# Graph layers on eight cores: the second graph's features loaded and multiplied first, degrees from sums of block pairs

## The chip, the cores and the metric

The kernel runs on all eight cores of one Trainium2 chip. Sixteen graphs are shared out, two per core, and no core talks to another. A core has a matrix engine (PE in the profile, with PEld its weight loads), a vector engine (DVE), a scalar engine (ACT), a general-purpose engine (POOL) and a sync engine (SP), which here only issues transfers. Engines work side by side, each in its own program order, and meet at semaphores. The metric is the device time in microseconds of one execution, that of the slowest core.

## The reference

Per graph: 512 nodes, 256 features, a sparse weighted adjacency `adj` with self-loops. Two residual layers, each followed by a layer norm:

```
Ah  = adj + I;  dh = rsqrt(row sums of Ah)                    # "degrees"
x1  = layernorm(x + relu((dh Ah dh) x kernel + bias))          # layer 0
Xw  = x1 Wv + bv;  s = Xw aw (source and target scores)
T   = adj * exp(leaky_relu(s_j + s_i + ab));  T /= row sums
out = layernorm(x1 + relu(x1 W0 + T x1 W1 + T T x1 W2 + biases))   # layer 1
```

Everything is fp32. The degrees of a graph are needed before its features can be scaled by `dh`, and the scaled features are needed before the product with `Ah` can start.

## The kernel before

A graph's adjacency arrives transposed, as four blocks of 128 rows (`at[g]`, two transfers of two blocks each); the features arrive transposed too (`xt[g]`, two blocks `f`). Each fp32 product is made as three products of split numbers: a high part (`_hi`, rounded to the matrix engine's fast fp32 type) and a low part (`_lo`, the rest); hi·hi, hi·lo and lo·hi are summed in PSUM. So every operand costs two element-wise operations, one to round it (mostly on ACT) and one to subtract (DVE or POOL).

The order of every engine is written out by hand in the code, so nothing is scheduled at run time; each engine goes down its list and stops at the first instruction whose semaphore is not up. SP issues the loads in one list: `xt[0]`, both halves of `at[0]`, `wv_t`, `xt[1]`, `bias0`, both halves of `at[1]`, then the weights of layer 1. The kernel matrix comes on ACT's own queue. All loads are issued before the first one is needed, so they form one long line of bytes.

The stages at the start, which the change touches:

- Ten warm-up matmuls (line 396), then the features of graph 0 times `kern` ("xk", lines 238 to 256): 24 matmuls, the tiles 0 to 2 before and tile 3 after the degrees.
- Degrees of graph 0 (line 272): an all-ones matrix times the four fp32 blocks of `at[0]`; each fp32 matmul shows as two rows. DVE picks the sums off the diagonal (`pick_degrees`, line 652), POOL takes them to the power -0.5 (`root_degrees`, line 937), ACT and DVE scale and split the xk tiles (`high_xkd` line 474, `low_xkd` line 663).
- `aggregate(0, i)`: the product with `Ah`, 12 matmuls per tile of rows, lines 232 to 234. The diagonal blocks with the self-loop (`add_loop`, line 943) have splits of their own (`high_diag`, `low_diag`).
- In the meantime `at[1]` is split (`high_adj` line 464, `low_adj` line 644) and `xt[1]` is split (ACT line 523, POOL line 953). After `aggregate(0, 3)` PE makes the degrees of graph 1 from the split adjacency (lines 278 and 279, eight matmuls), then xk of graph 1 (`xk1`, 24 matmuls), then `aggregate(1, i)`.
- DVE also finishes layer 0 (`make_h0` line 670, `make_r0` line 675, `row_stats`, `moments`, `add_eps`). From there on layer 1 follows, which the change leaves as it is but for three waits.

Two moments are used as marks below: **T**, the start of `aggregate(0, 0)`, and **A**, the start of `aggregate(1, 0)`.

## Time and profile before

| what | value |
|---|---|
| timed runs: median, lowest, highest | 90.17, 87.71, 91.55 us |
| the profiled execution: its own time | 87.04 us |
| the same execution: span of its slowest core (core 2) | 85.3 us |
| spans of the eight cores | 82.8 to 85.3 us |
| busy on core 2: PE, DVE, ACT, POOL | 75.5, 62.2, 46.1, 38.5 us |
| HBM read by core 2 | 4.98 MB |

The time of the execution lies 1.74 us over the longest span, since the span counts from the first to the last instruction. Times in the rows further down are microseconds from the start of a core's span. In a timeline row stand the start, the length, the engine, the line of the code, the operation, output and inputs, the number of merged instructions, and, in brackets, how long the engine idled before it and who ended that. In a windows row each engine's busy time in a stretch is followed by the granted PE clock (1.00 is full, 0.50 half), the share of the DMA engines and the GB/s moved.

### The profile page before, as it was taken

Reading aid. Unit: us, or ns where it says so; the run is one execution under the profiler, and the core shown is the slowest. Engines: PE = TensorE matmul, PEld = TensorE weight load, DVE = VectorE, ACT = ScalarE, POOL = GpSimd, SP = SyncE. Lnnn points to the kernel's source line nnn. Section 1 sums busy time; section 2 is a strip of 40 time slices with the busy share of each in tenths; the row PEclk is TensorE's granted clock in tenths of the full one; section 3 lists DMA queues with packets and bytes.
Section 4 is the critical chain, followed back from the end, with each engine's and each line's share of the span. In section 5 each row is a group of like instructions: output and inputs, shape, how many; then the busy total and the mean of one; then the engine's idle time right before and its main releaser. Section 6 shows DMA issues by size and latency. Waiting matters only on the chain.

```text
span 85.3 us, 1571 instructions; the slowest of 8 cores (82.8 to 85.3 us)
## 1 busy us (share of the span) xinstructions
PE 75.5 (89%) x510; PEld 68.1 (80%) x510; DVE 62.2 (73%) x190; ACT 46.1 (54%) x93; POOL 38.5 (45%) x66
## 2 busy tenths in 40 slices
PE   3973999989999999999799999999999999999400
PEld 2743964989989899999478898889999999999300
DVE  2006936786999790999935849958999979999960
ACT  2405533199045752614699999999947250225220
POOL 4000530529966968945413351030450095966450
PEclk9999569999999999999999999999999999999996
DMA  0899999995000000000000000000000000000642
GB/s 12 208 235 280 192 314 310 285 324 184 3 0 0 4 0 0 0 8 0 0 4 4 0 0 0 8 0 0 0 0 0 0 8 0 4 0 0 246 144 102
DMA packets 3128, 6.13 MB, mean 72 GB/s; under 512 B 432, under 2 KB 1840, under 8 KB 3120
## 3 DMA queue, kind: packets, MB, share of 16 engines
q1 hardware_dynamic: 2832, 5.77, 22.4%
q10 hardware_dynamic: 288, 0.27, 1.7%
q8 instruction: 4, 0.07, 0.4%
q14 instruction: 4, 0.03, 0.1%
HBM read 4.98 MB, written 1.05 MB: 71 GB/s over the span
## 4 chain that ended last, share of the span: by engine, by line
PE 57%; DVE 17%; DMA 8%; issue 7%; ACT 5%; POOL 2%; POOLq 1%; DVEq 0%; ACTq 0%
PE bank L232 16%; PE bank L234 15%; PE bank L233 15%; DMA kern_raw<-in_kern 8%; PE bank L272 5%; DVE r L670 4%; DVE r L675 3%; ACT r_hi L474 2%; DVE m_lo L644 2%; DVE stats L681 2%; PE bank L326 2%; POOL dh L937 2%; PE bank L243 1%; PE bank L253 1%; PE bank L248 1%
## 5 line engine op out<-in xcount | busy, mean ns | idle before, releaser
L232 PE MATMUL bank<-r_hi,m_hi 128*128 128x256 f32 x56 | 16.4, 293 | 0.0
L233 PE MATMUL bank<-r_lo,m_hi 128*128 128x256 f32 x56 | 15.8, 283 | 0.0
L234 PE MATMUL bank<-r_hi,m_lo 128*128 128x256 f32 x56 | 15.8, 283 | 0.0
L972 POOL TENSOR_TENSOR u<-u,bias 128x256 f32<-128x256 f32 x8 | 6.4, 806 | 14.3 <-ACT u L487 14.2
L232 PEld LDWEIGHTS bank<-r_hi,m_hi 128*128 128x128 f32 x56 | 10.7, 191 | 0.2 <-issue 0.2
L958 POOL TENSOR_TENSOR rstd<-var_eps,minus_half 128x1 f32<-128x1 f32 (+1 forms) x12 | 7.3, 608 | 7.8 <-DVE var_eps L689 7.6
L233 PEld LDWEIGHTS bank<-r_lo,m_hi 128*128 128x128 f32 x56 | 10.7, 191 | 0.0
L234 PEld LDWEIGHTS bank<-r_hi,m_lo 128*128 128x128 f32 x56 | 10.7, 191 | 0.0
L232 PE MATMUL bank<-v_hi,m_hi 128*128 128x258 f32 x32 | 9.0, 283 | 0.0
L234 PE MATMUL bank<-v_hi,m_lo 128*128 128x258 f32 x32 | 9.0, 281 | 0.0
L233 PE MATMUL bank<-v_lo,m_hi 128*128 128x256 f32 x32 | 9.0, 280 | 0.0
L943 POOL TENSOR_TENSOR r<-at,ident 128x128 f32<-128x128 f32 x8 | 4.7, 609 | 9.1 <-DMA at<-in_adj_t 9.1
L714 DVE TENSOR_TENSOR at<-at,e_exp 128x512 f32<-128x512 f32 x8 | 5.5, 689 | 3.6 <-ACT e_exp L509 3.6
L644 DVE TENSOR_TENSOR m_lo<-at,m_hi 128x512 fp32r<-128x512 f32 x8 | 6.4, 821 | 2.3 <-ACT m_hi L464 2.3
L527 ACT ACTIVATE y<-r,shift,rstd 128x256 f32<-128x256 f32 x6 | 3.4, 596 | 8.1 <-POOL shift L965 8.1
L681 DVE BATCH_NORM_STATS2 stats<-r 128x6 f32<-128x256 f32 x16 | 6.6, 424 | 0.1
L232 PE MATMUL bank<-w_hi,t_hi 128*128 128x512 f32 x16 | 6.6, 411 | 0.0
L233 PE MATMUL bank<-w_lo,t_hi 128*128 128x512 f32 x16 | 6.3, 397 | 0.0
L234 PE MATMUL bank<-w_hi,t_lo 128*128 128x512 f32 x16 | 6.3, 394 | 0.0
L532 ACT ACTIVATE x<-r,shift,rstd 128x256 f32<-128x256 f32 x8 | 4.4, 594 | 3.6 <-POOL shift L965 3.6
L718 DVE TENSOR_TENSOR m_lo<-at,m_hi 128x512 fp32r<-128x512 f32 x8 | 6.1, 797 | 0.1
L233 PEld LDWEIGHTS bank<-v_lo,m_hi 128*128 128x128 f32 x32 | 6.1, 190 | 0.0
(109 smaller groups left out, 220.3 us busy)
## 6 DMA issues: line engine op xcount, KB each, us to landing
at<-in_adj_t SPq DMA_DIRECT2D x4, 512.0 KB, 11.1
xt<-in_x_t SPq DMA_DIRECT2D x2, 512.0 KB, 8.6
e_leaky<-in_w SPq DMA_DIRECT2D x2, 256.0 KB, 12.3
out<-y SPq DMA_DIRECT2D x1, 512.0 KB, 2.7
out<-y SPq DMA_DIRECT2D x4, 128.0 KB, 2.0
bk_rep<-in_bk SPq DMA_DIRECT2D x1, 384.0 KB, 13.0
kern_raw<-in_kern ACTq DMA_DIRECT2D x1, 256.0 KB, 6.4
e_exp<-in_wv_t SPq DMA_DIRECT2D x1, 256.0 KB, 10.8
```

The costliest lines, as they stand in the source:

```text
L232: pe.matmul(dst[:, 0:r_hi.shape[-1]], l_hi, r_hi, start=(start and n == 0), stop=False)
L233: pe.matmul(dst[:, 0:r_lo.shape[-1]], l_hi, r_lo, start=False, stop=False)
L234: last = pe.matmul(dst[:, 0:r_hi.shape[-1]], l_lo, r_hi, start=False, stop=(stop and n == len(terms) - 1))
L272: last = pe.matmul(bank[DEG_BANK][:, :], ones[:, :], at[0][:, j, :], start=(j == 0), stop=(j == NB - 1))
L532: act.activation(x1[g][:, i, :], r0[g][:, i, :], ACT.Identity, scale=rstd[0][g][:, i:i + 1], bias=shift[0][g][:, i:i + 1]).then_inc(x1_don ...
L644: dve.tensor_tensor(ah_lo[g][:, j, :], at[g][:, j, :], ah_hi[g][:, j, :].bitcast(F32), ALU.subtract)\
L681: dve.bn_stats(stats[layer][g][:, i, :], src[:, i, :]).then_inc(stat_done[layer][g], 1)
L714: dve.tensor_tensor(at[g][:, j, :], at[g][:, j, :], e_exp[:, j, :], ALU.mult).then_inc(s_done[g], 1)
L718: dve.tensor_tensor(s_lo[g][:, j, :], at[g][:, j, :], s_hi[g][:, j, :].bitcast(F32), ALU.subtract)\
L943: pool.tensor_tensor(diag[g][:, j, :], at[g][:, j, rows(j)], ident[:, :], ALU.add)\
L958: pool.tensor_tensor(rstd[layer][g][:, i:i + n], var_eps[layer][g][:, i:i + n], minus_half[:, 0:n], ALU.pow).then_inc(rstd_done[layer][g], n)
L972: pool.tensor_tensor(u10[g][:, i, 1, :], u10[g][:, i, 1, :], bias1[:, :], ALU.add)\
```

## The change

On SP `xt[1]` is loaded second, ahead of both halves of `at[0]`. The xk product of graph 1 moves up from behind `aggregate(0, 3)` to directly behind that of graph 0, ahead of the first degrees; both graphs share the banks 0, 1, 6 and 7, each in its half. Its splits move with it: ACT rounds `xt[1]` ahead of `at[0]`, and DVE, no longer POOL, subtracts.

The degrees come from sums of block pairs: two element-wise additions of 128 x 512, then two fp32 matmuls with the all-ones matrix, in the place of four fp32 matmuls (graph 0) or eight split ones (graph 1). DVE adds the pairs of graph 0 (`sum_pair`), POOL those of graph 1 (`sum_pair1`). The degrees of graph 1 stand on PE behind `aggregate(0, 1)`, and no longer wait for the split.

The split of the diagonal is cut in halves for graph 0 and goes from DVE to POOL; for graph 1 `low_diag` on POOL moves behind `root_degrees(1, ...)`. On DVE `make_h0(0, 2)` and `make_r0(0, 2)` move behind the degrees of graph 1, and `low_xkd(1, ...)` ahead of `make_h0(0, 3)`. On ACT `high_w10` moves behind `high_xkd(1, ...)`.

PE's list around the degrees of graph 0, before (the number behind a name is the graph, `bank` a PSUM bank, `m_hi` and `m_lo` the split adjacency, `t_hi` and `t_lo` the split features):

```order
L253 MATMUL bank6<-kern_lo,t_hi_0 128x256
L272 MATMUL bank4<-at_0,ones 128x512 [waits ld_at0_0,const_done] x2
L272 MATMUL bank4<-at_0,ones 128x512 [waits ld_at0_1,const_done] x2
L243 MATMUL bank7<-kern_hi,t_hi_0 128x256 [waits kern_hi_done,xt_hi_done_0_0]
L292 MATMUL bank2<-ident,xt_0 128x128 [waits const_done]
L302 MATMUL bank5<-vectors,e_exp 128x2 [waits ld_vectors,ld_wv]
L232 MATMUL bank2<-r_hi_0,v2_lo_0 128x256 [waits xkd_lo_done_0,diag_lo_done_0]
```

And now, one row for each kind:

```order
L256 MATMUL bank7<-kern_lo,t_hi_0 128x256
L246 MATMUL bank0<-kern_hi,t_hi_1 128x256 [waits kern_hi_done,xt_hi_done_1_0]
L251 MATMUL bank0<-kern_hi,t_lo_1 128x256 [waits xt_lo_done_1_0]
L256 MATMUL bank0<-kern_lo,t_hi_1 128x256 [waits kern_lo_done]
L267 MATMUL bank4<-u10_0,ones 128x512 [waits pairs_summed_0,const_done] x2
L280 MATMUL bank2<-ident,xt_0 128x128 [waits const_done]
L290 MATMUL bank5<-vectors,e_exp 128x2 [waits ld_vectors,ld_wv]
```

The 24 matmuls of graph 1's features now stand between those of graph 0 and the degrees, and wait for `xt[1]`; the degrees wait for sums, not for the transfers themselves.

POOL's list from the self-loops of graph 0 to the roots of graph 1, before:

```order
L943 TENSOR_TENSOR r1_0<-at_0,ident 128x128 [waits ld_at0_1,const_done] x2
L937 TENSOR_TENSOR dh_0<-deg1_0,minus_half 128x2 [waits deg1_done_0,const_done] x2
L953 TENSOR_TENSOR t_lo_1<-xt_1,t_hi_1 128x512 [waits xt_hi_done_1_0]
L943 TENSOR_TENSOR r1_1<-at_1,ident 128x128 [waits ld_at1_0,const_done] x2
L943 TENSOR_TENSOR r1_1<-at_1,ident 128x128 [waits ld_at1_1,const_done]
L953 TENSOR_TENSOR t_lo_1<-xt_1,t_hi_1 128x512 [waits xt_hi_done_1_1]
L943 TENSOR_TENSOR r1_1<-at_1,ident 128x128 [waits ld_at1_1,const_done]
L948 TENSOR_TENSOR v2_lo_1<-r1_1,v2_lo_1 128x512 [waits diag_hi_done_1]
L937 TENSOR_TENSOR dh_1<-deg1_1,minus_half 128x2 [waits deg1_done_1,const_done] x2
```

And now:

```order
L939 TENSOR_TENSOR r1_0<-at_0,ident 128x128 [waits ld_at0_1,const_done] x2
L933 TENSOR_TENSOR dh_0<-deg1_0,minus_half 128x2 [waits deg1_done_0,const_done] x2
L944 TENSOR_TENSOR v2_lo_0<-r1_0,v2_lo_0 128x256 [waits diag_hi_done_0]
L949 TENSOR_TENSOR u10_1<-at_1 128x512 [waits ld_at1_0]
L939 TENSOR_TENSOR r1_1<-at_1,ident 128x128 [waits ld_at1_0,const_done]
L949 TENSOR_TENSOR u10_1<-at_1 128x512 [waits ld_at1_1]
L939 TENSOR_TENSOR r1_1<-at_1,ident 128x128 [waits ld_at1_0,const_done]
L939 TENSOR_TENSOR r1_1<-at_1,ident 128x128 [waits ld_at1_1,const_done] x2
L933 TENSOR_TENSOR dh_1<-deg1_1,minus_half 128x2 [waits deg1_done_1,const_done] x2
L944 TENSOR_TENSOR v2_lo_1<-r1_1,v2_lo_1 128x512 [waits diag_hi_done_1]
```

The two subtractions of `xt[1]` have given way to the two pair sums (`u10_1`), and the low part of graph 1's diagonal (`v2_lo_1`, 128x512) stands behind the roots `dh_1`, not ahead of them.

The core of the diff:

```diff
-    XK_BANKS = ((0, 1, 6, 7), (6, 6, 7, 7))
+    XK_BANKS = (0, 1, 6, 7)
-    AGG_BANKS = ((2, 3, 0, 1), (4, 2, 3, 0))
-    TURN_BANKS = ((5, 1), (7, 5))
+    AGG_BANKS = ((2, 3, 5, 2), (4, 5, 3, 0))
+    TURN_BANKS = ((2, 1), (7, 5))
...
             load_xt(0)
+            load_xt(1)
             load_at(0)
             sp.dma_start(wv_t_raw, wv_t).then_inc(ld_wv, 16)
-            load_xt(1)
...
+            def degrees(g, h):
+                if g == 1 and h == 0:
+                    pe.wait_ge(deg1_done[0], NB)
+                pe.wait_ge(const_done, 5)
+                pe.wait_ge(pairs_summed[g], h + 1)
+                last = pe.matmul(bank[DEG_BANK][:, :], ones[:, :], pair_sum[g][:, h, :], start=(h == 0),
+                                 stop=(h == NB // 2 - 1))
...
             def aggregate(g, i):
+                pe.wait_ge(diag_lo_done[g], 2 if i < 2 and g == 0 else NB)
...
+            for g in range(GRAPHS):
+                for f in range(FB):
+                    xk_hi_hi(g, f)
+                    xk_lo_hi(g, f)
+                    xk_hi_lo(g, f)
+            degrees(0, 0)
+            degrees(0, 1)
             unturn_x(0, 0)
             unturn_x(0, 1)
             score_weights()
             aggregate(0, 0)
             aggregate(0, 1)
+            degrees(1, 0)
+            degrees(1, 1)
             unturn_x(0, 2)
             aggregate(0, 2)
             unturn_x(0, 3)
             aggregate(0, 3)
-            for j in range(NB):
-                degrees(1, j)
-            for i in range(NB):
-                xk1(i)
...
             def high_xkd(g, i):
-                act.wait_ge(xk_done[g], i + 1 if g == 0 else 2 * (i // 2) + 2)
+                act.wait_ge(xk_done[1], i + 1)
...
+            high_xt(1, 0)
+            high_xt(1, 1)
+            high_adj(0, 0)
+            high_adj(0, 1)
+            high_diag(0, 0, 2)
+            high_adj(0, 2)
+            high_adj(0, 3)
+            for i in range(NB):
+                high_xkd(0, i)
+            high_diag(0, 2, 2)
...
+            def sum_pair(h):
+                dve.wait_ge(ld_at[0][h], 16)
+                dve.tensor_tensor(pair_sum[0][:, h, :], at[0][:, 2 * h, :], at[0][:, 2 * h + 1, :], ALU.add)\
+                   .then_inc(pairs_summed[0], 1)
...
+            low_xt(1, 0)
+            low_xt(1, 1)
+            sum_pair(0)
+            low_adj(0, 0)
+            low_adj(0, 1)
+            sum_pair(1)
+            low_adj(0, 2)
             pick_degrees(0)
-            low_diag(0)
+            low_adj(0, 3)
...
-            make_h0(0, 2)
-            make_r0(0, 2)
             moments(0, 0, 0)
             moments(0, 0, 1)
             add_eps(0, 0, 0, 2)
             pick_degrees(1)
+            make_h0(0, 2)
+            make_r0(0, 2)
+            for i in range(NB):
+                low_xkd(1, i)
             make_h0(0, 3)
             make_r0(0, 3)
-            for i in range(NB):
-                low_xkd(1, i)
...
+            def sum_pair1(h):
+                pool.wait_ge(ld_at[1][h], 16)
+                pool.tensor_tensor(pair_sum[1][:, h, :], at[1][:, 2 * h, :], at[1][:, 2 * h + 1, :], ALU.add)\
+                    .then_inc(pairs_summed[1], 1)
...
             root_degrees(1, 0)
             root_degrees(1, 2)
+            low_diag(1, 0, NB)
```

## Rows read from the trace of the kernel before

**Rows 1.** Span and mean granted PE clock, two of the eight cores.

```profile
core 1: 85.1 us, clock 0.973
core 2: 85.3 us, clock 0.972
```

**Rows 2.** Busy time by stretch, core 2; the 0.50 is the granted clock.

```profile
9.00:12.00 3.00, 3.00 (x13) 2.48 (x13) 2.17 (x4) 0.89 (x3) 1.01 (x2) 0.50 0.95 242
...
43.00:80.00 37.00, 36.91 (x270) 34.70 (x268) 30.68 (x91) 25.18 (x52) 14.10 (x22) 1.00 0.03 11
```

**Rows 3.** Timeline of core 2 while loading: ACT, then PE.

```profile
11.95 1.15 ACT L464 ACTIVATE m_hi<-at 128x512 fp32r<-128x512 f32 x2 [2.11 <-DMA at<-in_adj_t]
...
10.50 0.84 PE L253 MATMUL bank<-kern_lo,t_hi 128*128 128x256 f32 x3
11.14 4.12 PE L272 MATMUL bank<-at,ones 128*128 128x512 f32 x8
```

**Rows 4.** Timeline of core 2 from the degrees to T: DVE, ACT, PE.

```profile
15.29 0.29 DVE L652 CUSTOM_DVE_ANT_0 deg_terms<-bank,ident 128x128 f32<-128x128 f32 x1 [1.22 <-PE bank L272]
...
16.79 1.56 ACT L474 ACTIVATE r_hi<-bank,dh 128x256 fp32r<-128x256 f32 x4 [3.17 <-POOL dh L937]
...
17.92 0.36 PE L232 MATMUL bank<-r_hi,v_lo 128*128 128x256 f32 x1 [0.29 <-DVE r_lo L663]
```

**Rows 5.** Timeline of core 2's DVE between T and A.

```profile
19.94 0.86 DVE L644 TENSOR_TENSOR m_lo<-at,m_hi 128x512 fp32r<-128x512 f32 x1 [0.86 <-ACT m_hi L464]
...
25.39 0.47 DVE L670 SCALAR_TENSOR_TENSOR r<-bank,dh,bias 128x256 f32<-128x256 f32 x1
...
26.23 0.24 DVE L685 BATCH_NORM_AGGREGATE mean_var<-stats 128x2 f32<-128x6 f32 x2
...
26.72 0.29 DVE L652 CUSTOM_DVE_ANT_0 deg_terms<-bank,ident 128x128 f32<-128x128 f32 x1
```

**Rows 6.** Timeline of core 2: PE behind `aggregate(0, 3)`, then A.

```profile
24.25 0.40 PE L278 MATMUL bank<-m_hi,ones_r 128*128 128x512 f32 x1
...
26.15 0.28 PE L232 MATMUL bank<-kern_hi,t_hi 128*128 128x256 f32 x1
...
28.96 0.60 PE L292 MATMUL bank<-ident,xt 128*128 128x128 f32 x4
29.70 0.35 PE L232 MATMUL bank<-r_hi,v_lo 128*128 128x256 f32 x1
...
31.49 0.28 PE L232 MATMUL bank<-r_hi,m_hi 128*128 128x256 f32 x1
```

**Rows 7.** Timeline of core 2's POOL between T and A.

```profile
20.21 1.75 POOL L943 TENSOR_TENSOR r<-at,ident 128x128 f32<-128x128 f32 x3
21.92 1.74 POOL L953 TENSOR_TENSOR t_lo<-xt,t_hi 128x512 fp32r<-128x512 f32 x1
...
25.27 1.35 POOL L948 TENSOR_TENSOR v_lo<-r,v_lo 128x512 fp32r<-128x512 f32 x1 [0.74 <-ACT v_lo L468]
27.40 1.36 POOL L937 TENSOR_TENSOR dh<-deg,minus_half 128x2 f32<-128x2 f32 x2 [0.78 <-DVE deg L652]
```

**Rows 8.** Core 1: SP's issues; time to landing of both `xt`, and of `wv_t`.

```profile
2.10 1.15 SPq L208 DMA_DIRECT2D e_exp<-in_wv_t  x1
3.29 1.05 SPq L200 DMA_DIRECT2D xt<-in_x_t  x1
...
DMA to landing us min/median/max: 6.1/9.2/12.3
...
e_exp<-in_wv_t SPq DMA_DIRECT2D x1, 256.0 KB, 12.1
```

**Rows 9.** Timeline of core 1: T.

```profile
17.82 0.36 PE L232 MATMUL bank<-r_hi,v_lo 128*128 128x256 f32 x1 [0.29 <-DVE r_lo L663]
```

**Rows 10.** Timeline of core 0: the last two blocks of the degrees.

```profile
12.03 1.95 PE L272 MATMUL bank<-at,ones 128*128 128x512 f32 x4 [1.10 <-DMA at<-in_adj_t]
```

**Rows 11.** Timeline of core 6: all four blocks of the degrees.

```profile
10.90 3.67 PE L272 MATMUL bank<-at,ones 128*128 128x512 f32 x8 [2.77 <-DMA at<-in_adj_t]
```

More of the change, by code:

```diff
@@ L103, in blocks @@
             return tensor[:, b:b + 2, :].rearrange("p b n -> p (b n)").rearrange("p (i q) -> p i q", q=P)
+        pair_sum = [u10[g][:, :, :, :].rearrange("p b k f -> p (b k f)").rearrange("p (h n) -> p h n", n=N)
+                    for g in range(GRAPHS)]
         diag = [blocks(r1[g], 0) for g in range(GRAPHS)]
@@ L236, in three_passes, with xk_hi_hi @@
                 return last
-            def xk0_hi_hi(f, tiles):
-                pe.wait_ge(xt_hi_done[0][f], 1)
+            def xk_hi_hi(g, f):
+                pe.wait_ge(xt_hi_done[g][f], 1)
                 pe.wait_ge(kern_hi_done, f + 1)
-                for i in tiles:
-                    pe.matmul(xk_ps(0, i), xt_hi[0][:, f, rows(i)], kern_hi[:, f, :], start=(f == 0), stop=False)
-            def xk0_lo_hi(f, tiles):
-                pe.wait_ge(xt_lo_done[0], f + 1)
-                for i in tiles:
-                    pe.matmul(xk_ps(0, i), xt_lo[0][:, f, rows(i)], kern_hi[:, f, :], start=False, stop=False)
@@ L250, in xk0_hi_lo, with xk_lo_hi, xk_hi_lo @@
-            def xk0_hi_lo(f, tiles):
+                for i in range(NB):
+                    pe.matmul(xk_ps(g, i), xt_hi[g][:, f, rows(i)], kern_hi[:, f, :], start=(f == 0), stop=False)
+            def xk_lo_hi(g, f):
+                pe.wait_ge(xt_lo_done[g][f], 1)
+                for i in range(NB):
+                    pe.matmul(xk_ps(g, i), xt_lo[g][:, f, rows(i)], kern_hi[:, f, :], start=False, stop=False)
+            def xk_hi_lo(g, f):
                 pe.wait_ge(kern_lo_done, f + 1)
-                for i in tiles:
-                    last = pe.matmul(xk_ps(0, i), xt_hi[0][:, f, rows(i)], kern_lo[:, f, :], start=False,
+                for i in range(NB):
+                    last = pe.matmul(xk_ps(g, i), xt_hi[g][:, f, rows(i)], kern_lo[:, f, :], start=False,
@@ L254, in xk0_hi_lo @@
                                      stop=(f == FB - 1))
                     if f == FB - 1:
-                        last.then_inc(xk_done[0], 1)
-            def xk1(i):
-                pe.wait_ge(xkd_lo_done[0], 3 + i // 2)
-                pe.wait_ge(xt_lo_done[1], FB)
-                three_passes(xk_ps(1, i), [(xt_hi[1][:, f, rows(i)], xt_lo[1][:, f, rows(i)], kern_hi[:, f, :],
-                                            kern_lo[:, f, :]) for f in range(FB)]).then_inc(xk_done[1], 1)
-            def degrees(g, j):
-                if g == 1 and j == 0:
+                        last.then_inc(xk_done[g], 1)
@@ L417, in _ @@
             aggregate(0, 3)
-            for j in range(NB):
-                degrees(1, j)
-            for i in range(NB):
-                xk1(i)
             unturn_x(1, 0)
@@ L808, in _ @@
             pick_degrees(1)
+            make_h0(0, 2)
+            make_r0(0, 2)
+            for i in range(NB):
+                low_xkd(1, i)
             make_h0(0, 3)
             make_r0(0, 3)
-            for i in range(NB):
-                low_xkd(1, i)
             row_stats(0, 0, 2)
@@ L1008, in _ @@
             set_constants()
-            for j in range(NB):
-                add_loop(0, j)
+            add_loop(0, 0)
+            add_loop(0, 1)
+            low_diag(0, 0, 2)
+            add_loop(0, 2)
+            add_loop(0, 3)
             root_degrees(0, 0)
             root_degrees(0, 2)
-            low_xt1(0)
+            low_diag(0, 2, 2)
+            sum_pair1(0)
             add_loop(1, 0)
-            add_loop(1, 1)
-            add_loop(1, 2)
-            low_xt1(1)
-            add_loop(1, 3)
-            low_diag(1)
+            sum_pair1(1)
+            for j in range(1, NB):
+                add_loop(1, j)
             root_degrees(1, 0)
             root_degrees(1, 2)
+            low_diag(1, 0, NB)
             root(0, 0, 0, 2)
```

78 lines of the change are left out of this document (24 added, 54 removed).

## The prediction

> **What bounds the kernel now.** I read the spans of the cores first, then busy time by stretch, then the timelines from the loads to A. The slowest cores are 1 and 2 [rows 1]. Behind 43 us PE is busy 36.91 of 37.00 us [rows 2], with matmuls that the change leaves alone, so whatever moves A moves the end by as much. The question is when A comes. On core 2 it comes in three steps: the second half of `at[0]` lands at 11.95 [rows 3]; DVE picks the degrees at 15.29 and T follows at 17.92 [rows 4]; A follows at 29.70 [rows 6], 11.78 us behind T. In the first step PE is what is late: its six half-speed rows of graph 0's features and the eight degree rows run without a break from 11.14 on [rows 3], and the granted clock from 9 to 12 us is 0.50, the level of 1.2 GHz [rows 2]. Between T and A it is DVE: it works in its order until `pick_degrees` at 26.72 [rows 5], and A comes 2.98 us after that.
>
> **The change, part by part.** All sums are made against the profiled execution of 87.04 us (span 85.3), which is below the lowest timed run shown (87.71) and 3.5% below their median of 90.17.
>
> *The load order.* `xt[1]`, 512 KB, moves ahead of 1024 KB of adjacency. How late `at[0]` gets, no row of before shows; two landings enclose it. On core 1 `wv_t` is issued at 2.10 and lands 12.1 us later, at 14.2; `xt[1]` is issued at 3.29 and lands 12.3 later (the longer one of the two), at 15.6 [rows 8]. Counted in bytes, 2048 KB are in when `wv_t` has landed (`kern` 256, `xt[0]` 512, `at[0]` 1024, `wv_t` 256) and 2560 with `xt[1]`. The second half of `at[0]` now stands at 2304 KB, half way. So I take 14.9, and keep 14.2 and 15.6 for the range. `at[1]` has the same bytes ahead of it as before and costs nothing.
>
> *Degrees of graph 0.* Two fp32 blocks cost 1.95 [rows 10], so one 0.98; four become two. Their sums cost DVE one addition of 128x512 each, 0.86 by the same shape [rows 5]; I take 0.8. From the landing of the last half to the end of the degrees that is 0.8 + 0.98 + 0.1, say 1.9, where core 0 needed 1.95 for the two blocks alone: nothing gained or lost, if PE is free. From there to T stays as it was, 17.92 - 15.29 = 2.63 [rows 4]: picking, roots, scaling, and beside it the transposes and score weights on PE. On core 1: 14.9 + 1.9 + 2.6 = 19.4, against 17.82 [rows 9], a loss of 1.6.
>
> *The features ahead of the degrees.* 24 matmuls took 26.15 to 28.96 behind `aggregate(0, 3)`, 2.81 us or 0.117 each [rows 6]; they now stand in the way of the degrees. On core 2 the first 18 matmuls end at 11.14; three took 0.64 start to start, 0.213 each, at the lower level [rows 2, 3]. The remaining six of graph 0 end at 12.4, the 24 of graph 1 at 15.2, and the two degree matmuls at 17.2. Those ended at 15.29, so T goes from 17.92 to 19.8: a loss of 1.9, paid to PE rather than to the transfer. ACT's two roundings and DVE's two subtractions of `xt[1]` lie in the wait for `at[0]`, and cost nothing as long as that wait is there.
>
> *From T to A.* What goes from PE is the eight split degree matmuls (24.25 to 26.15) and the 24 above, 4.71 us in all [rows 6]; what comes is two fp32 matmuls, 1.95. That does not come back one for one, since DVE ends the wait. In DVE's list the piece from 19.94 to 26.72 took 6.78; `make_h0(0, 2)` and `make_r0(0, 2)`, 25.39 to 26.23, move out: 5.94 are left [rows 5]. It starts when ACT has rounded the first block of `at[1]`: ACT's scaling ends at 18.35, T + 0.4 [rows 4], a half diagonal and one block behind it come to about 0.9, so T + 1.3 instead of T + 2.0, as the roundings of `xt[1]` no longer lie there. `pick_degrees(1)` thus starts at T + 7.3 instead of T + 8.8.
>
> Its new input must be there by then. POOL, whose subtraction of half a diagonal ends by T + 1.5, adds two pairs with one self-loop between. A POOL operation of 128x512 took 1.35 and, beside DVE's subtraction of the adjacency, 1.74; a self-loop 0.58 [rows 7]. With 1.5 each the second sum is there at T + 5.1, the last degree matmul ends at T + 6.2. PE stops for the second sum for a microsecond, and behind it `aggregate(0, 2)` and `(0, 3)` are queued; they end at about T + 9.2, ahead of A. By the Trainium skill (SBUF — State Buffer, section "Who interferes with whom") a VectorE instruction with two SBUF inputs and a GpSimd one that reads SBUF exclude each other for the whole instruction; the row of 1.74 agrees with a stall but not with a whole 0.86 on top of 1.35. By the rule the second sum would come at T + 6.5, the pick 0.3 us late, and the sum would be 87.9.
>
> What is late next is `low_diag(1)`, which now stands behind both roots on POOL. From pick to roots 0.68 (26.72 to 27.40), two roots 1.36, `low_diag` 1.35 [rows 5, 7]: 3.4 us behind T + 7.3 and a signal, so A at T + 10.8, not T + 11.78. The scaled features alone would have allowed T + 10.3 or earlier by the old 2.98. So 1.0 us is gained. A little more comes behind A: the first tile took 31.49 - 29.70 = 1.79 for 12 matmuls, since the scaled features dribbled in [rows 6]; now they are complete, and 12 x 0.117 leaves 1.4. Gain: 0.35. The new waits for banks behind A (transposes of `x1` on `make_r0(0, 3)`, and the like) hang on work that ends before `aggregate(1, 1)` does; I cost them at nothing.
>
> *Sum.* Core 2: +1.9 - 1.0 - 0.35 = +0.55. Core 1: +1.6 - 1.35 = +0.25. The slowest is core 2 with 85.85, and the execution 87.04 + 0.55 = **87.6 us**. Bounds: on core 1 the landing at 14.2 or 15.6 moves it by 0.7 either way; with 15.6 core 1 stands at +0.95, with `low_diag` beside a slow DVE operation (1.74) at 1.35. With 14.2, and core 2 at full clock, -0.45. The forecast's own range is 86.5 to 88.4.
>
> **The rivals.**
>
> *The adjacency is not late.* If the 512 KB cost less than the rows suggest, because transfers fill a line that had gaps, T stays and the 1.35 us come in full: 85.7. If also PE's pile-up on core 2 dissolves (degrees end 1.9 behind the landing at 11.95, so at 13.9 instead of 15.29), core 2 gains 1.4 more: 84.3. For it: PE was late there, not the transfer. Against it: the 12 us landings on core 1 [rows 8] look like a full line. Chance 0.16, three quarters of it with the pile-up gone too.
>
> *Slower: PE falls to half clock at T.* PE now idles more while loading: between the features and the degrees, and again ahead of T. On core 2 the granted clock was 0.50 from 9 to 12 us, in the middle of the loads [rows 2]; if such a stretch fell on T, 12 matmuls of `aggregate(0, 0)` would take 0.213 instead of 0.117, 1.15 more, and as many for the next tile. DVE waits for the first tile, so A is late by 1.15 to 1.9, say 1.5: 89.1. Against it: core 6 waited 2.77 us ahead of its degrees and ran eight rows in 3.67 [rows 11], no slower than core 0's four in 1.95. It decides from 1.2 us on. The Trainium skill (TensorE: Matmul & The Clock Gate, section "HAM oscillation — how this bites in real kernels") says that waits for transfers between bursts of matmuls can start each burst at the lower clock; core 2 agrees, core 6 does not. Chance 0.2.
>
> *The change does nothing between T and A*: DVE or POOL has as much to do as before, A stays at T + 11.8, and the later T is paid in full: 87.04 + 1.9 = 88.9. Against it: 0.84 of DVE and 0.7 of ACT are visibly moved out [rows 5]. Chance 0.06.
>
> **How the numbers follow.** The forecast has 0.58. About 2% is what a measurement of this kernel can tell from no change: 85.3 and 88.8 here. Under 85.3 lies that part of the first rival, 0.12; over 88.8 lie the half clock and the last rival, most of each, 0.22, and a late landing on several cores, 0.02. Within: 0.64. The range starts at the first rival's 85.7. It goes up to 90.7, over the half clock's 89.1, since timed runs stand above the profiled execution: the median shown by 3.6%, which makes 90.7 of the forecast.
>
> **What would show it.** Second half of `at[0]` rounded on core 1 between 14.2 and 15.6. T on the slowest core at 19.4 to 19.8. `low_diag(1)` on POOL ending just before A, and DVE's picks of graph 1 at T + 7.3 without a wait for PE. From T to A 10.8 us. It would be wrong if T came before 18.5 (the loads were not the price), if a granted clock of 0.5 stood in the 3 us behind T, or if A waited for anything but `low_diag(1)`.

## The result, and the profile after

The changed kernel took 90.18 us in the median (89.59 to 92.65), the kernel before 88.96 us beside it (87.71 to 91.55). The ratio is 1.0328, interval 1.0259 to 1.0396: **slower**, where the forecast had 0.6% and called it no change. The profiled execution took 90.04 us, 3.00 more than that of before. Ratios with an interval, here and below, compare undisturbed executions alone, so they are not the quotients of the medians, and where too few were undisturbed none is given.

The spans of the cores, as the view by core lists them:

```profile
core 0: 83.3 us, clock 0.986
core 1: 86.1 us, clock 0.962
core 2: 86.0 us, clock 0.962
...
core 5: 88.3 us, clock 0.965
core 6: 83.9 us, clock 0.985
```

This answers to [rows 1]. The mean over the eight spans went from 84.4 to 85.2 us, only 0.8 more. The spread went from 2.5 us (82.8 to 85.3) to 5.0 (83.3 to 88.3), and the slowest core sets the time. It is now core 5, which was the fastest before. Against core 2 of before, which set the time then, core 5 has T at 20.77 instead of 17.92 (+2.85), A at T + 12.22 instead of T + 11.78 (+0.44), and 55.3 us behind A instead of 55.6 (-0.3). Together that is the 3.0.

What makes T late on core 5 stands in PE's timeline (start, length, engine, line, operation, shapes, count, idle time ahead):

```profile
7.83 1.19 PE L246 MATMUL bank<-kern_hi,t_hi 128*128 128x256 f32 x4 [1.76 <-ACT kern_hi L530]
8.82 1.05 PE L251 MATMUL bank<-kern_hi,t_lo 128*128 128x256 f32 x4
...
12.24 1.05 PE L256 MATMUL bank<-kern_lo,t_hi 128*128 128x256 f32 x4
...
13.89 0.63 PE L251 MATMUL bank<-kern_hi,t_lo 128*128 128x256 f32 x4
...
16.23 1.88 PE L267 MATMUL bank<-u,ones 128*128 128x512 f32 x4
...
20.77 0.55 PE L235 MATMUL bank<-r_hi,v_lo 128*128 128x256 f32 x1 [0.99 <-DVE r_lo L654]
```

PE idles 1.76 us for `kern`, and then, from the second group on, four feature matmuls take 0.85 us start to start, 0.213 each, which is the step of the lower clock level (1.2 GHz). From 13.9 on four take 0.47, or 0.117 each. Graph 0's 24 features take 7.83 to 13.09, 5.26 us, where 24 x 0.117 would be 2.81. Graph 1's stand behind them, and only at 16.23 can the degrees begin, without any wait: VectorE's second sum ended at 14.21. T follows 4.54 us later, with PE idle for 0.99 us just before it, 0.29 in the kernel before [rows 9].

Core 5 is not alone in this. Cores 1, 2 and 7 also began their features late, at 8.0 to 8.3 us, and ran some twelve of them or more at the step of 0.213; on these four cores T is 19.7 to 20.8. The other four began at 5.9 to 6.6, and T is 17.0 to 17.7 there.

Behind T the clock fell again, as the windows of core 5 show (busy time and count of PE, weight loads, DVE, ACT, POOL, then the granted clock, DMA share, GB/s):

```profile
18.00:20.70 2.70, 1.78 (x17) 1.69 (x15) 2.10 (x11) 1.07 (x3) 1.41 (x2) 0.99 0.90 275
20.70:24.00 3.30, 3.23 (x15) 3.27 (x16) 2.40 (x7) 2.87 (x7) 2.36 (x2) 0.50 0.07 27
```

A clock of 0.50 from T on makes the first tile, twelve matmuls, 2.69 us long start to start (20.77 to 23.46) instead of 1.6. Core 4 shows the same (17.0 to 21.0 at 0.57, the tile 2.42); it was early and did not set the time.

On the cores that kept their clock behind T, the way to A went as foreseen. Core 0, PE's row at A in the changed kernel (T is 17.02):

```profile
28.01 0.38 PE L235 MATMUL bank<-r_hi,v_lo 128*128 128x256 f32 x1 [0.61 <-POOL v_lo L944]
```

A comes at T + 10.99, and what it waits for is POOL's L944, `low_diag(1)`.

### The profile page after: what moved, and what is told of

Its sections match the earlier page's. It is cut to its first block, busy times and chain, and to the rows that moved or that the text cites. A ratio compares the mean times of both kernels' runs of the same rounds, so it can differ in the third digit from the quotient of the medians.

```text
span 88.3 us, 1559 instructions; the slowest of 8 cores (83.3 to 88.3 us)
## 1 busy us (share of the span) xinstructions
PE 76.3 (86%) x502; PEld 69.1 (78%) x502; DVE 65.5 (74%) x193; ACT 46.4 (53%) x94; POOL 41.1 (47%) x68
## 4 chain that ended last, share of the span: by engine, by line
PE 61%; DVE 17%; DMA 7%; issue 4%; POOL 4%; ACT 2%; POOLq 1%; DVEq 0%; ACTq 0%
PE bank L235 16%; PE bank L237 16%; PE bank L236 15%; DMA kern_raw<-in_kern 7%; PE bank L246 4%; DVE m_lo L635 4%; DVE r L661 3%; PE bank L251 3%; PE bank L256 3%; DVE r L666 2%; POOL dh L933 2%; PE bank L267 2%; PE bank L316 2%; DVE stats L672 2%; POOL v_lo L944 1%
## 5 line engine op out<-in xcount | busy, mean ns | idle before, releaser
L235 PE MATMUL bank<-r_hi,m_hi 128*128 128x256 f32 x56 | 16.7, 298 | 0.0
L236 PE MATMUL bank<-r_lo,m_hi 128*128 128x256 f32 x56 | 16.4, 292 | 0.0
L237 PE MATMUL bank<-r_hi,m_lo 128*128 128x256 f32 x56 | 16.3, 291 | 0.0
L236 PEld LDWEIGHTS bank<-r_lo,m_hi 128*128 128x128 f32 x56 | 11.3, 201 | 0.0
L237 PEld LDWEIGHTS bank<-r_hi,m_lo 128*128 128x128 f32 x56 | 11.3, 201 | 0.0
L235 PEld LDWEIGHTS bank<-r_hi,m_hi 128*128 128x128 f32 x56 | 11.3, 201 | 0.0
L939 POOL TENSOR_TENSOR r<-at,ident 128x128 f32<-128x128 f32 x8 | 5.8, 738 | 8.4 <-DMA at<-in_adj_t 8.4
L635 DVE TENSOR_TENSOR m_lo<-at,m_hi 128x512 fp32r<-128x512 f32 x8 | 7.4, 933 | 0.1
L462 ACT ACTIVATE r_hi<-bank,dh 128x256 fp32r<-128x256 f32 x8 | 3.1, 476 | 7.9 <-POOL dh L933 7.9
L709 DVE TENSOR_TENSOR m_lo<-at,m_hi 128x512 fp32r<-128x512 f32 x8 | 6.2, 798 | 0.1
## 6 DMA issues: line engine op xcount, KB each, us to landing
bk_rep<-in_bk SPq DMA_DIRECT2D x1, 384.0 KB, 13.3
e_exp<-in_wv_t SPq DMA_DIRECT2D x1, 256.0 KB, 11.3
```

The lines of the kernel that those rows point to most:

```text
L235: pe.matmul(dst[:, 0:r_hi.shape[-1]], l_hi, r_hi, start=(start and n == 0), stop=False)
L236: pe.matmul(dst[:, 0:r_lo.shape[-1]], l_hi, r_lo, start=False, stop=False)
L237: last = pe.matmul(dst[:, 0:r_hi.shape[-1]], l_lo, r_hi, start=False, stop=(stop and n == len(terms) - 1))
L635: dve.tensor_tensor(ah_lo[g][:, j, :], at[g][:, j, :], ah_hi[g][:, j, :].bitcast(F32), ALU.subtract)\
L709: dve.tensor_tensor(s_lo[g][:, j, :], at[g][:, j, :], s_hi[g][:, j, :].bitcast(F32), ALU.subtract)\
L939: pool.tensor_tensor(diag[g][:, j, :], at[g][:, j, rows(j)], ident[:, :], ALU.add)\
```

## The experiments

Twelve kernels ran, each beside the kernel before. Three theories were in play. *Queue*: the 24 features that now stand in front of the degrees make T late. *Load*: `xt[1]` in front of the adjacency makes the adjacency land later, and T with it. *Clock*: PE idles more while loading, falls to half clock, and one core of eight that is hit sets the time. The table has, from one profiled execution each, the start of POOL's first self-loop (the first half of `at[0]` has then landed) and T, as mean over the eight cores and on the latest core, T to A on a core with full clock, and the longest span.

| kernel | ratio to before | first landing | T | T to A | longest span |
|---|---|---|---|---|---|
| before | 1 | 9.6 / 11.0 | 17.0 / 17.9 | 11.78 | 85.3 |
| after | 1.033 | 10.7 / 12.2 | 18.7 / 20.8 | 10.98 | 88.3 |
| e1 after, 14 warm-ups | 1.010 | 10.7 / 12.2 | 18.2 / 19.0 | 10.98 | 86.0 |
| e2 before, 14 warm-ups | 0.982 | 9.1 / 10.4 | 16.3 / 16.7 | 11.77 | 85.4 |
| e3 after, features later | 1.025 | 11.0 / 12.5 | 18.9 / 20.2 | 11.23 | 88.6 |
| e4 before, new load order | 1.023 | 11.3 / 12.2 | 18.9 / 20.2 | 11.78 | 87.6 |
| e5 = e4, 14 warm-ups | 1.014 | 10.8 / 12.5 | 17.7 / 21.6 | 11.78 | 88.9 |
| e6 = e1, wait at T filled | no interval | 11.3 / 13.3 | 18.9 / 20.5 | 10.98 | 86.4 |
| e7 after, old load order | 1.032 | 9.2 / 11.2 | 16.6 / 19.6 | 13.13 | 87.9 |
| e8 = e1, `low_diag(1)` first | 1.016 | 11.1 / 12.4 | 18.5 / 19.2 | 11.6 | 86.9 |
| e9 = e6, features later | 1.036 | 10.8 / 12.3 | 18.5 / 21.7 | 11.23 | 88.9 |
| e10 = e6, sums first | no interval | 10.9 / 12.5 | 18.6 / 19.5 | 10.98 | 87.0 |
| e11 = e9 and e10 | 1.013 | 11.2 / 12.4 | 18.8 / 19.6 | 11.23 | 86.0 |
| e12 = e5, wait filled | 1.009 | 10.9 / 12.0 | 18.5 / 19.2 | 11.78 | 86.5 |

Two figures in the expectations below need care. They give e3's T to A as 11.44, which is the start of the tile's second matmul; A itself comes at T + 11.23. And the 1.96 us that they call the first tile behind T are fifteen matmuls, up to the diagonal block of the next tile; the tile's own twelve take 1.6.

**e1 and e2: the clock while loading.** Both kernels, e1 the changed one, with

```
-    WARM_UPS = 10
+    WARM_UPS = 14
```

> The changed kernel with 14 warm-up matmuls in the place of 10, so that PE is busy until about 7.6 us, when the last cores get their first loads. In the changed kernel the slowest core (5) stepped 24 feature matmuls at 0.213 us and had T at 20.8. Clock theory (PE drops to half clock after its wait for the first loads, and 48 matmuls in front of the degrees pay for it): they step at 0.117 on every core, T = 7.8 + 48 x 0.117 + 1.9 + 2.65 = 18.0 on the slowest core, A 11 us later, time 0.97 of the changed kernel, about 0.99 to 1.00 of the kernel before. Queue theory (the 24 matmuls of graph 1 in front of the degrees are what costs, at either clock, 2.8 us): T on the slowest core not under 19.5, 1.02 of the kernel before. Load theory (the adjacency lands too late): T unchanged at 19.8 to 20.8, 1.03.

> The kernel before with 14 warm-up matmuls in the place of 10: the control for the clock. Clock theory: cores 1 and 2 lost about 1.3 us to 0.213 instead of 0.117 per matmul and to slower degrees; T on the slowest core 17.0 instead of 17.9, 0.99 of the kernel before. Queue and load theory say nothing against 1.00.

e1: ratio 1.010 (1.0014 to 1.0186); e2: 0.9815 (0.9728 to 0.9903). Four more matmuls on zeros thus take about 2.2% from the changed kernel and 1.9% from the one before, and e2 is faster than both kernels of this case. In e2 no core's T is later than 16.7. The half clock while loading is a price that both kernels paid; what the change adds is almost the same with the clock of the features held (1.010 against 0.9815, 2.9%; in e1 all 48 step by 0.117 to 0.138 us on every core) as without (3.3%). So the clock while loading is not the whole of it. Behind T the clock still fell on four cores of e1 (see e6).

**e4, e5, e12: the load order alone.** The kernel before, with one line moved:

```
             load_xt(0)
+            load_xt(1)
             load_at(0)
             sp.dma_start(wv_t_raw, wv_t)
-            load_xt(1)
```

> The kernel before with one part of the change alone: xt[1] is issued second, ahead of both halves of at[0]. Load theory: the second half of at[0] lands 1 to 2.5 us later than at 11.9 to 12.5, T moves by as much, 1.01 to 1.03 of the kernel before. Clock and queue theory: on the slowest cores PE, not the adjacency, sets the end of the degrees, so T on them moves by under 0.5 us, 1.00.

Ratio 1.0231 (1.0157 to 1.0304): this line alone costs two thirds of what the change costs. PE's degrees and T on core 6, and its windows:

```profile
12.19 5.37 PE L272 MATMUL bank<-at,ones 128*128 128x512 f32 x8 [3.38 <-DMA at<-in_adj_t]
20.23 0.36 PE L232 MATMUL bank<-r_hi,v_lo 128*128 128x256 f32 x1 [0.29 <-DVE r_lo L663]
```

```profile
9.00:11.00 2.00, 0.00 (x0) 0.00 (x0) 0.00 (x0) 0.00 (x0) 0.00 (x0) 1.00 0.87 245
...
13.00:15.00 2.00, 2.00 (x4) 0.75 (x3) 2.00 (x3) 1.55 (x4) 1.47 (x3) 0.50 0.93 334
```

The adjacency comes at 12.2 instead of 10.9 [rows 11]; PE has idled 3.38 us by then, runs into a clock of 0.50, and the degrees take 5.37 instead of 3.67. Landing and clock each cost. On three of the four cores that waited over 2.6 us for the adjacency (3, 5 and 6) the degrees ran at half clock and took 5.37; on core 1, which waited 3.16, they took 3.67. So a long wait can bring on the lower clock, and need not.

e5 is e4 with 14 warm-ups, which make the idle stretch shorter; e12 is e5 with ten more matmuls on zeros between the features and the degrees:

```
+            warm_up_clock(10)
             for j in range(NB):
                 degrees(0, j)
```

> The kernel before, with graph 1's features loaded second as in e4 and 14 warm-up matmuls as in e2: against e2 the load order is the only difference. In e4 the first half of the adjacency came 0.6 to 1.3 us later, and on cores 3, 5 and 6 TensorE had stood idle for 2.6 to 3.4 us by then, ran the eight half-blocks of the degrees in 5.37 us instead of 3.67, at a granted clock of 0.50. Landing theory (the later landing itself is the cost): the degrees still start at 11.5 to 12.2 on the late cores and T is 17.7 to 18.5 there, against at most 16.7 in e2; ratio to before 0.997 to 1.008. Clock theory (the cost of e4 was the half clock that followed the idle stretch): with the features ending later the idle stretch is shorter, the degrees take 3.67 us everywhere, T at most 17.2, ratio 0.980 to 0.990, like e2's 0.9815.

> e5 with 10 warm-up matmuls (2.13 us) between the features of tiles 0 to 2 and the degrees, so that TensorE doesn't idle until the adjacency is there (in e5 core 6 idled 3.73 us for it, ran the degrees in 6.49 us instead of 3.67 at a granted clock of 0.50, and had T at 21.61 where the other seven had 16.1 to 17.75). Clock theory (what the load order costs is that): no core's degrees over 4.1 us, T at most 17.7 on all eight, ratio 0.985 to 0.997. Landing theory (the later adjacency costs by itself): T 17.8 to 18.8 on the late cores, ratio 0.998 to 1.010. If the filler matmuls themselves are in the way (a landing earlier than their end), the cores with the earliest adjacency lose up to 1 us, T 16.5 to 17.5 there, without setting the time.

e5: ratio 1.0139 (0.9997 to 1.0280). On seven cores the degrees kept full clock and T was 16.1 to 17.75, 17.1 in the mean, 0.8 later than e2's 16.3. Core 6 got the adjacency at 12.4 after idling 3.73 us, and everything fell on it:

```profile
12.44 6.49 PE L272 MATMUL bank<-at,ones 128*128 128x512 f32 x8 [3.73 <-DMA at<-in_adj_t]
```

T was 21.61 there and the span 88.9, with the others at 83.9 to 85.2. That execution was the longest of four and is not in the ratio. e12: ratio 1.0086 (1.0053 to 1.0118), degrees 3.59 to 3.67 on all cores, so the clock loss is gone, and nine of ten executions lie within 87.98 and 88.58. But T is 17.9 to 19.2, and seven of eight cores show no wait for the adjacency ahead of the degrees: the fillers themselves hold PE there, as the third branch of the expectation had it, though on more cores and with more weight than it allowed. How much of e12 is landing and how much filler is therefore not settled. Against e2, the load order costs 0.8 us of T where the clock holds, and some 5 us on the one core where it did not.

**e3, e9, e10, e11: the queue.** In e3 graph 1's features go behind `aggregate(0, 1)`, the load order stays:

```
-            for g in range(GRAPHS):
             ...
+            features(0)
             ...
             aggregate(0, 1)
+            pe.wait_ge(xkd_lo_done[0], NB)
+            features(1)
```

> The changed kernel with the 24 feature matmuls of graph 1 moved on PE behind aggregate(0, 1), ahead of the degrees of graph 1; the load order stays changed. Queue theory, and clock theory as far as the half-speed matmuls stand in front of the degrees: on the slowest core the degrees of graph 0 end at 15.2 and T is at 17.9 instead of 19.8 to 20.8; T to A grows from 11.0 to 11.5 since PE has 2.8 us more there; 0.99 to 1.00 of the kernel before. Load theory: T stays at 19.5 or later, 1.03.

Ratio 1.0253 (1.0190 to 1.0316): the queue theory failed in this form. With nothing between the features and the degrees PE idled for VectorE's sums, ran its last degrees at half clock on cores 1, 5 and 7 (core 7 set the latest T), and the twelve matmuls of the first tile in 2.36 to 2.71 us on five cores. So e9 held the clock with 14 and 6 warm-ups, and with the fillers of e6 (below); e10 put VectorE's second sum ahead of two subtractions of the adjacency; e11 did both. e9 against e6, beside e3's edit, and e10 against e6:

```
             features(0)
+            warm_up_clock(6)
             degrees(0, 0)
```

```
             sum_pair(0)
+            sum_pair(1)
             low_adj(0, 0)
             low_adj(0, 1)
-            sum_pair(1)
```

> Against e6 one thing is different: the 24 matmuls of graph 1's features (2.8 us at full clock) stand behind aggregate(0,1) and no longer in front of the degrees, with 6 warm-up matmuls (1.28 us) behind graph 0's features to keep the clock. Load order, pair sums and the filled wait before T stay. Queue theory (the features in front of the degrees are what makes T late): T on the mean of the eight cores falls from e6's 18.9 to 17.4 to 18.0 and on the latest core from 20.5 to at most 18.7; T to A grows from 10.98 to about 11.44 as in e3; ratio 0.992 to 1.004. Rival (behind the features the adjacency and VectorE's sums are as late anyhow): mean T falls by less than 0.5, A comes no earlier, ratio 1.008 to 1.018.

> Against e6 one move on VectorE: the sum of the second pair of blocks of A(0) goes directly behind the first, ahead of low_adj(0,0) and low_adj(0,1). In e6 TensorE waited between the two degree matmuls on six of eight cores, up to 1.23 us, for that sum (cores 4 and 7, the two latest, 1.23 each). Theory that VectorE's order is behind it (both halves had landed): the wait falls to at most 0.3 on the late cores, their T from 20.1 to 20.5 to 18.9 to 19.3, ratio 0.998 to 1.005. Rival (the second half lands late, and the sum would wait for it): the wait stays, the low parts of the adjacency come later too, T the same or later, ratio 1.009 to 1.015.

> e9 and e10 together: features of graph 1 behind aggregate(0,1), both sums first. If both theories hold, degrees start when the first sum is there (12 to 13.5) and end within 2.3 us; T at most 18.0 on the latest core, mean 16.9 to 17.4; T to A 11.44; ratio 0.985 to 0.998. What is then left against e2 (0.9815) is the load order. If neither holds, ratio 1.008 to 1.02.

In e9 mean T fell from e6's 18.9 to 18.5 only: the rival held. The 24 features gone, PE waits for VectorE, as on core 5:

```profile
11.93 1.10 PE L267 MATMUL bank<-u,ones 128*128 128x512 f32 x2 [0.82 <-DVE u L655]
14.25 1.10 PE L267 MATMUL bank<-u,ones 128*128 128x512 f32 x2 [1.23 <-DVE u L655]
```

On core 4 the second wait was 2.23 us, the clock fell, the score weights and fillers ran at half speed and T was 21.74, which set that execution's time; the ratio is 1.036 (1.0226 to 1.0492). In e10 that wait is gone on all eight cores, and the degrees end at 15.15 in the mean instead of e6's 16.20, but mean T is 18.6 all the same. VectorE, core 0:

```profile
11.67 0.69 DVE L650 TENSOR_TENSOR u<-at 128x512 f32<-128x512 f32 x1 [0.95 <-DMA at<-in_adj_t]
12.28 2.94 DVE L637 TENSOR_TENSOR m_lo<-at,m_hi 128x512 fp32r<-128x512 f32 x3
15.14 0.28 DVE L645 CUSTOM_DVE_ANT_0 deg_terms<-bank,ident 128x128 f32<-128x128 f32 x1
```

PE's degrees ended at 13.84, but three subtractions stand ahead of the pick on VectorE, and it comes at 15.14. e11 has T at 18.8 and ratio 1.013 (1.0028 to 1.0232), short of the 0.985 to 0.998 expected. There too the pick comes 1.00 to 1.54 us behind the end of the degrees, on all eight cores. Core 0, PE's degrees and VectorE's pick:

```profile
11.27 2.26 PE L267 MATMUL bank<-u,ones 128*128 128x512 f32 x4
```

```profile
14.81 0.28 DVE L650 CUSTOM_DVE_ANT_0 deg_terms<-bank,ident 128x128 f32<-128x128 f32 x1
```

So e10 and e11 did not take VectorE's subtractions out of the way; they moved them from in front of the second sum to in front of the pick. Behind the first landing the degrees end after 4.85 us in e1, 4.84 in e9, 4.22 in e10 and 3.75 in e11 (means of eight cores). With the pick directly behind the degrees, and T 2.66 us behind their end as in e1, e11's mean T would be 17.6, an estimate; that order was not tried. Neither queue alone is the cause: the features alone (e9) brought the degrees no nearer to the landing, both edits together 1.1 us.

**e7: the pair sums without the load order.** The changed kernel with SP's loads as before, the splits of `xt[1]` behind the scaled features of graph 0 on ScalarE and VectorE, and the rest of e9's edits, but no fillers between the features and the degrees. SP's list, and VectorE's (ScalarE's two roundings move likewise):

```
             load_xt(0)
-            load_xt(1)
             load_at(0)
             sp.dma_start(wv_t_raw, wv_t)
+            load_xt(1)
             ...
-            low_xt(1, 0)
-            low_xt(1, 1)
             sum_pair(0)
             ...
             take_score_weights()
+            low_xt(1, 0)
+            low_xt(1, 1)
```

> The pair sums alone: the changed kernel with the loads in the order of before (second features behind the first adjacency), graph 1's features multiplied behind aggregate(0,1) with their splits moved there on ScalarE and VectorE, low_diag(1) ahead of the roots on GpSimd, 14 warm-up matmuls and the 8 matmuls on zeros of e6. Theory that the change loses by what it puts ahead of the first adjacency, and that the pair sums are sound: T 15.9 to 16.9 as in e2, T to A 11.4 to 11.7 (e3 had 11.44 with the features in that place, e2 11.77), ratio 0.970 to 0.982. Rival (the pair sums themselves cost, through VectorE's sum that the degrees wait for, 0.65 us and more, and TensorE's idle wait for it): T 17.2 or later, ratio 0.99 to 1.01.

One thing in that text is wrong: `low_diag(1)` did not go ahead of the roots in the kernel that ran, it stood behind them as in the changed kernel. At T the theory held: seven cores at 15.2 to 17.0, mean 16.2, against e2's 16.3. So the pair sums in themselves cost T nothing there. Core 4 idled between the sums, fell to half clock and had 19.6. Between T and A it went wrong: VectorE and POOL, core 2 (T is 16.92):

```profile
18.21 2.58 DVE L631 TENSOR_TENSOR t_lo<-xt,t_hi 128x512 fp32r<-128x512 f32 x2
...
26.72 0.29 DVE L649 CUSTOM_DVE_ANT_0 deg_terms<-bank,ident 128x128 f32<-128x128 f32 x1
```

```profile
18.50 1.74 POOL L955 TENSOR_TENSOR u<-at 128x512 f32<-128x512 f32 x1
...
28.73 1.27 POOL L950 TENSOR_TENSOR v_lo<-r,v_lo 128x512 fp32r<-128x512 f32 x1
```

The splits of `xt[1]`, 2.58 us beside POOL's sums, now stand in VectorE's list; the pick comes at T + 9.80 instead of T + 7.65, and A at T + 13.13. Core 0 set the time (87.9): the first half of graph 1's adjacency came only at 20.6 there, so that T to A was 14.69, and behind A the clock fell to 0.50. With VectorE as the splitter, the gain between T and A thus needs `xt[1]` split before T, and so loaded early: what the change gains there and what it loses at T hang on the same transfer. Leaving the splits on POOL beside the pair sums was not tried. Ratio 1.032 (1.0188 to 1.0454).

**e8: what releases A.** e1 with one line of POOL's list moved:

```
+            low_diag(1, 0, NB)
             root_degrees(1, 0)
             root_degrees(1, 2)
-            low_diag(1, 0, NB)
```

> e1 with one move: on GpSimd low_diag(1), whose end releases A in after (the wait of 0.60 us on every undisturbed core), goes ahead of the two root_degrees(1). Forecast's step (GpSimd's low_diag(1) ends the wait): T to A 10.2 to 10.5 instead of 10.98, what ends last is then the scaled features (xkd) of graph 1; ratio 1.002 to 1.006 against e1's 1.010. Rival: the roots come later by the 1.3 us of low_diag, the scaled features wait for them and T to A stays at 10.9 or grows to 11.5; ratio 1.010 to 1.017.

The rival held: A at T + 11.6 on cores with full clock. POOL and PE, core 1 (T is 17.26):

```profile
25.68 1.30 POOL L944 TENSOR_TENSOR v_lo<-r,v_lo 128x512 fp32r<-128x512 f32 x1 [0.87 <-DVE deg L643]
26.94 1.36 POOL L933 TENSOR_TENSOR dh<-deg,minus_half 128x2 f32<-128x2 f32 x2
```

```profile
28.87 0.36 PE L235 MATMUL bank<-r_hi,v_lo 128*128 128x256 f32 x1 [1.22 <-DVE r_lo L654]
```

Put first, `low_diag(1)` still starts only at T + 8.42; the roots, put first, start at T + 8.34 (e1, core 0). The row puts its wait down to VectorE, but the part that `low_diag(1)` needs, ScalarE's rounding of the diagonal, ended at 25.54, T + 8.28, so it could not start much earlier in any place of the list. Whichever of the two goes second releases A. The order of the changed kernel is the better one.

**e6: the idle time ahead of T.** e1 with eight matmuls on zeros into the half of a bank that is free until T:

```
             score_weights()
+            for n in range(8):
+                pe.matmul(bank[AGG_BANKS[0][0]][:, 0:F], warm_up[:, 0:P], warm_up[:, 0:F], start=True, stop=True)
             aggregate(0, 0)
```

> The changed kernel with 14 warm-up matmuls (e1), and 8 matmuls on zeros of 256 columns (0.117 us each, 0.94 us) put between the score weights and T, where TensorE idles 0.99 us on every core of after and e1 and 0.29 in the kernel before. In after two of eight cores (4 and 5) and in e1 three (1, 4, 6) ran the first tile behind T in 2.2 to 3.3 us instead of 1.96. Theory that this idle stretch is what drops the clock at T: first tile 1.96 us and T to A 10.98 on all eight cores, profiled slowest core 0.3 to 0.9 us below e1's 86.0, ratio 1.000 to 1.006. Rival (the clock at T falls for another reason, or the slowest core is set by T alone): two or three cores with a long first tile again, ratio as e1, 1.010.

No core took longer than 1.96 us for the first fifteen matmuls behind T, where e1 had four that did (cores 1, 4, 6 and 7; the expectation counted three) and e8, with the same idle time, six. T to A was 10.97 to 10.99 on seven cores. So filling the idle 0.99 us behind the thin work of transposes and score weights kept the clock behind T. The idle time alone does not drop it: in e11 PE idled 0.88 to 1.43 us ahead of T behind the eight fillers, and no core fell; in e10 0.38 to 1.19 on seven cores, and one fell (core 3, after 0.89). The time did not fall with e6 (the shortest execution took 87.58 us, that of the kernel before beside it 86.52): cores 4 and 7 set it, with T at 20.5 and 20.1, where PE waited 1.23 us for VectorE's second sum and, on core 4, ran the second half of the degrees, the transposes and part of the score weights at half clock (the degrees' second half took 2.03 instead of 1.10). That the filled gap holds the clock is shown in one profile of eight cores; that it is worth time in this kernel is not.

## Why the prediction was wrong

**What held.** T on core 2: 19.8 forecast, 19.74 measured, and for the reason given. PE there runs from the features into the degrees without a wait:

```profile
14.73 0.64 PE L256 MATMUL bank<-kern_lo,t_hi 128*128 128x256 f32 x4
15.20 1.88 PE L267 MATMUL bank<-u,ones 128*128 128x512 f32 x4
...
19.74 0.35 PE L235 MATMUL bank<-r_hi,v_lo 128*128 128x256 f32 x1 [0.99 <-DVE r_lo L654]
```

From T to A: 10.8 forecast, 10.97 to 10.99 measured on six cores, with `low_diag(1)` ending the wait, as named. The second pair sum on POOL was there at T + 5.4 (T + 5.1 forecast), the pick at T + 7.65 (7.3). Behind A 0.35 was to be gained, and about 0.3 was. By these terms core 2 was to be 0.55 longer; it is 86.0 instead of 85.3, 0.7. POOL on core 2:

```profile
21.32 1.75 POOL L949 TENSOR_TENSOR u<-at 128x512 f32<-128x512 f32 x1
...
23.90 1.26 POOL L949 TENSOR_TENSOR u<-at 128x512 f32<-128x512 f32 x1
...
29.40 1.27 POOL L944 TENSOR_TENSOR v_lo<-r,v_lo 128x512 fp32r<-128x512 f32 x1
```

The first sum stretched from 1.26 to 1.75 beside VectorE, the second not at all. VectorE's subtractions on the same core show why:

```profile
21.03 0.89 DVE L635 TENSOR_TENSOR m_lo<-at,m_hi 128x512 fp32r<-128x512 f32 x1
...
24.39 1.32 DVE L635 TENSOR_TENSOR m_lo<-at,m_hi 128x512 fp32r<-128x512 f32 x1
...
26.29 0.69 DVE L635 TENSOR_TENSOR m_lo<-at,m_hi 128x512 fp32r<-128x512 f32 x1
```

The first sum began at 21.32, within a subtraction, and lost 0.5 us; the second began at 23.90, ahead of one, and the subtraction took 1.32 instead of 0.69. The Trainium skill (SBUF — State Buffer, section "Who interferes with whom") says that the order of issue decides which of the two is held up, and these rows agree. The prediction had worked from the page that each sum would be held for a whole subtraction, which gave T + 6.5 for the second; that working was wrong: the first sum lost about what was left of the subtraction under way, the second nothing.

On core 1 the number was right by luck: T was forecast at 19.4 from the landing of the second half at 14.9, and came at 19.84. ScalarE rounded that half at 13.63 without a wait, and what PE's degrees stood behind was the features, which ran in part at half clock, up to 15.30. ScalarE and PE on core 1:

```profile
13.63 1.14 ACT L451 ACTIVATE m_hi<-at 128x512 fp32r<-128x512 f32 x2
```

```profile
15.30 1.88 PE L267 MATMUL bank<-u,ones 128*128 128x512 f32 x4
```

**The step that failed: "the slowest is core 2 with 85.85".** The sum was made for the two cores that were slowest before, and the time is that of the slowest of eight. Core 5, fastest before at 82.8, got `kern` late, ran graph 0's features at half clock, and had T at 20.77; then the clock fell once more behind T. Against core 2 of the same execution that is 1.0 us at T and 1.2 between T and A. Core 5 was the slowest in two of the three shortest executions of the changed kernel (88.3 and 88.5), core 2 in the third (87.8); in other kernels it was another core: core 6 in e4 and e5, core 0 in e7, core 4 in e9. The rows of before held the warning, since cores 1 and 2, two of eight, already ran part of their features at half clock [rows 2, 3]. The change put 24 more matmuls behind those features, and the four cores that were hit in it paid on their way to T, 19.7 to 20.8 against 17.0 to 17.7.

**The step that was mis-sized: half clock at T, chance 0.2.** The rival was described rightly, down to the first tile (1.15 more forecast for twelve matmuls; 0.82 on core 4 and 1.09 on core 5 measured) and the idle time ahead of T. A came 0.4 us later for it on core 4 and 1.2 on core 5, where 1.5 was forecast. But 0.2 was taken as a chance for the kernel. In the profiled execution two cores of eight were hit, in e1 four, in e8 six. A chance per core of even 0.2 leaves 0.8 to the power of eight, 0.17, for none being hit, if the cores are hit independently. The rival's 89.1 was also low, since it was added to core 2's T; on core 5 it came on top of a T a microsecond later. By the prediction's own list of what would make it wrong, a clock of 0.5 in the 3 us behind T stood in the profile. The Trainium skill (TensorE: Matmul & The Clock Gate, section "HAM oscillation — how this bites in real kernels") says that waits for transfers between bursts of matmuls can start each burst at the lower clock. By that the degrees behind a wait for the adjacency could run slow: core 6 of e4 and of e5 agree (3.38 and 3.73 us idle), core 1 of e4 (3.16) and core 6 of before (2.77) do not [rows 11].

**The load order** was priced as hidden on core 2 and at 1.6 us on core 1. It was not hidden. In the three profiles with the old order the first half of `at[0]` lands at 9.1 to 9.6 us in the mean, in the eleven with the new one at 10.7 to 11.3, and T follows: 16.3 to 17.0 against 17.7 to 18.9. The second half, whose landing the prediction put at 14.9 on core 1, had landed by 13.63 there and at 13.0 on core 5:

```profile
13.03 1.15 ACT L451 ACTIVATE m_hi<-at 128x512 fp32r<-128x512 f32 x2 [0.60 <-DMA at<-in_adj_t]
```

So the estimate by bytes was too long for the second half, while the cost of the order, by e4 alone 2.3%, was larger than its term in the sum, because on some cores the later landing also meant a longer idle stretch and a lower clock. Mean T moved by 1.7, near the 1.6 to 1.9 of the sum, but as a mean of unequal cores: between 0.1 earlier and 0.4 later on cores 0, 3, 4 and 6, 1.8 to 5.3 later on the others.

**The rivals.** "The adjacency is not late" fell: the first half landed 1.2 later in the mean. "The change does nothing between T and A" fell: 0.8 us were gained. Slower came out, and half clock had a part in it at two places: once in the features ahead of T (which the rival did not name) and once behind T (which it did). It is not all of it, since 2.9% remained with the features at full clock (e1 against e2).

**What stays open.** How much of the later T is the landing, PE's queue and VectorE's queue apart: with the clock held, e5's other seven cores put the load order at 0.8 us of mean T, and e1 is another 1.1 beyond them. That e11's degrees end as close behind the landing (3.75 us) as those seven cores' (3.82) speaks for the two queues together as the 1.1, but in e11 the pick was late instead, so no run shows it in T. Open too is whether core 5 would have been late with `kern` on time.

## What to carry to other kernels

When the time is that of the slowest of several cores, forecast the spread and not the two cores that happen to be slowest in one profile: take what the mean core gains or loses (here +0.8 us) and ask apart what an event on any one core costs (here 3 us), with the chance that a core is spared raised to the number of cores. A transfer moved ahead of another can be paid twice where the engine that waits for the other is TensorE, as on three cores of e4: once as the landing and once as the clock that fell with the idle time. A gain that needs an early load and a loss that comes from it are one term: price them together before calling the load hidden.
